# Opening an all-pairs-and-triples product kernel with the groups of two tiles, their factors selected from x by a matmul

## The chip, the cores and the metric

One core of a Trainium2 chip. The metric is the device time of one execution in microseconds (us). Engines: TensorE (PE) multiplies matrices, VectorE (DVE), ScalarE (ACT) and GpSimd (POOL) work elementwise, SyncE (SP) only issues DMA transfers. Each engine runs its own instructions in order; engines wait for one another by semaphores.

## The reference

`x` is 512 x 64 in float32. The features of a row are its 64 values, all 2016 products of two of them, and all 41664 products of three:

```python
pw = x[:, pairs[:, 0]] * x[:, pairs[:, 1]]
tp = x[:, trips[:, 0]] * x[:, trips[:, 1]] * x[:, trips[:, 2]]
feats = jnp.concatenate([x, pw, tp], axis=1)
h = feats @ W + b                      # W is 43744 x 512
hn = (h - mean) * rsqrt(var + 1e-5) * gamma + beta   # over the 512 outputs
return relu(hn)
```

All inputs and the output are float32.

## The kernel before

**Groups.** A triple (i, j, k) is x_i times the pair (j, k). For a fixed i the pairs are the last n of the list of pairs, so the kernel forms the list once, transposed (pairs on the 128 partitions, the 512 rows of x along the free axis), in 16 tiles of 128 pairs. Tile 1 is the end of the list, which every group uses; tile 16 the start. Group i multiplies its tiles with its rows of W on TensorE, and VectorE "drains" the result: `acc += psum * x_i`, one instruction for each of four blocks of 128 rows (line 842). "Group -1" is the pairs themselves, drained with a column of ones. What is left over in rows goes into 36 "packs" at the end.

**Numbers as two halves.** A float32 product is made of three matmuls on rounded (fp32r) halves: hi x hi, lo x hi, hi x lo (lines 899 to 901). ScalarE makes the high half by a copy (line 786 for weights, 750 for the pair tiles), VectorE the low half by a subtraction (815 and 808).

**Units.** The work is a list `UNITS`. A unit of kind "tile" is one tile of weights against one tile of pairs: four blocks of three matmuls, 12 in all. All engines walk the list in the same order: ScalarE casts unit u's weights into a ring of eight slots, VectorE subtracts, TensorE multiplies. VectorE drains a group two units after its last one (`DRAIN_LEAD`), in order with its splits.

**Three stages.** The head (`HEAD`, units 0 to 64, 24 groups one by one, with two sets of four PSUM banks in turn); then 13 joined pairs of groups (`JOINED`), which share matmuls on sums and differences by Strassen-Winograd's scheme with chunks of two tiles ("K" is a chunk's own halves, "S" its sums); then the packs, and the normalisation. `ALONE_GROUPS` is the number of head groups that come first and use only high tiles (11 to 16); `ALONE_END` is the unit after them.

**The pair tiles.** Each tile's factors come from `x_t` (x transposed, in DRAM) by row gathers, DMAs into `left` and `right`: a DMA for each run of pairs with one first member. By `pair_runs` and `even`, tile 16 takes 5 DMAs, tile 15 12, tiles 14 and 13 10 each, tiles 3, 4 and 5 14 each, tile 2 22, tile 1 32. GpSimd multiplies them into `prod` (line 693, `multiply`), makes the four sums of a chunk (703 to 708, `sums_of`) and stores the tile to `p_list` (677, `store`). `CHUNK_ORDER` says in which order chunks are made, before: 8, 7, 6, 1, 2, 3, 4, 5 (chunk c is tiles 2c - 1 and 2c). `BUILD_AT` says before which unit VectorE makes a chunk's low halves; ScalarE makes the high halves `ACT_LEAD` = 2 units earlier in its own order. The halves live in `a_hi` and `a_lo`, six chunks of eight places (0 to 3 for K, 4 to 7 for S). `place_free` (line 475) makes ScalarE wait for `w_used` (units that TensorE has finished) where a place had an earlier user.

**The opening.** ScalarE's queue issues the head's weight loads (`load_head`, line 761) and the right factors of the first two tiles; SP gathers all else (610, 635), then the bias `b` (637) and `x` into `scale` (638). After splitting unit 2, VectorE waits for `acc_in` (b), `x_in` and `scales_ready` (the column of ones, a memset of GpSimd at line 723) before its first drain. GpSimd does four products and four stores, then chunk 6 (two products, four sums, two stores), then the memset and 13 small sums of scale columns (728).

Of the kernel before, what the change touches and what calls it, by code (L numbers as in the profile page):

```python
# [13 lines left out]
P = 128  # L14
# [75 lines left out]


# [57 lines left out]
class Add:  # L149
# [12 lines left out]
          (10, 9), (8, 7), (6, 5), (4, 3), (2, 1), (0, -1)]  # L162
# [59 lines left out]
def plain_group(number, i, lo, hi, slots):  # L222

    n = hi - lo + 1
    load = add_load(f"G{number % 4}", slots, group=i, e=hi, n=n)

    first = 4 * ((number + len(HEAD)) % 2)
    banks = tuple(range(first, first + BT))

    order = list(range(n)) if number < ALONE_GROUPS else list(range(n - 1, -1, -1))  # L230
# [143 lines left out]
for _b in BUILDS:  # L374
# [5 lines left out]
def built_for(unit):  # L380
# [3 lines left out]
    if unit.what == "tile":  # L384
        e = max(unit.tiles)
        return BUILT["T", e] if ("T", e) in BUILT else BUILT["K", (e + 1) // 2]
    kind = "K" if A_SLOT[unit.what] < 4 else "S"
    return max(BUILT[kind, c] for c in range(unit.chunk - unit.width + 1, unit.chunk + 1))
# [3 lines left out]
PRODS = 4  # L392
TWO_SLOTS = 4
# [3 lines left out]
def build(nc, x, x_t, w, b, gamma, beta, out):  # L397
    ctx = ExitStack()
    with ctx:
# [25 lines left out]
        acc_in = sem("acc_in")  # L425
        scales_ready = sem("scales_ready")
# [27 lines left out]
        def tile_place(e):  # L454

            c, k = (e - 1) // 2 - (0 if e <= CAP else 3), 2 * (e % 2)
# [7 lines left out]
        def chunk_place(kind, c):  # L464
            if kind == "S":
                return a_hi[:, c - 1, 4:8, :], a_lo[:, c - 1, 4:8, :]
            c -= 0 if c <= CHUNKS else 3
# [9 lines left out]
        def place_free(kind, n):  # L477
# [4 lines left out]
            return ALONE_END if kind in "KS" and n in (4, 5) else 0  # L482
# [34 lines left out]
        bias = w_raw[:, RAW - 1, :]  # L517
# [34 lines left out]
        for f in range(PT + PACKS):  # L552
# [4 lines left out]
        def prod_count(f):  # L557
            return f + 1
# [12 lines left out]
        def _(sp):  # L571
            def load(n):
# [30 lines left out]
            def gather(f):  # L603
                if f >= GATHER:
                    sp.wait_ge(prod_ready, prod_count(f - GATHER))
                if f == PT:
# [60 lines left out]
        def _(pool):  # L667
            def store(f):
                s = prod_slot(f)
                pool.wait_ge(prod_ready, prod_count(f))  # L670
# [8 lines left out]
            def multiply(f):  # L679
                s = f % GATHER  # L680
                rows = P if f < PT else rows_of_pack(f - PT)
                if f >= PRODS:
                    pool.wait_ge(p_stored[prod_slot(f)], 16 * p_stores(f - PRODS))
                    if f < PT + PRODS:
                        pool.wait_ge(a_ready, BUILT["K", CHUNK_ORDER[f // 2 - 2]] if f // 2 > 3 else BUILT["T", PT + 3 - f // 2 * 2])
                if f in ONES:
                    n = LEAD if f < PT else D - LEAD
                    if f >= GATHER:
# [7 lines left out]
            def sums_of(c):  # L696
                n = S_ORDER.index(c)
                pool.wait_ge(prod_ready, prod_count(2 * CHUNK_ORDER.index(c) + 1))
# [31 lines left out]
            for c in CHUNK_ORDER[3:]:  # L730
# [7 lines left out]
        def _(act):  # L738
# [30 lines left out]
            head = 2  # L769
            for first in range(ACT_LEAD):  # L770
                for kind, n in BUILDS_BEFORE.get(first, []):
                    build_hi(kind, n)
# [23 lines left out]
        def _(dve):  # L796
# [6 lines left out]

            def build_lo(kind, n):
                dve.wait_ge(a_hi_ready, BUILT[kind, n])
# [89 lines left out]
        def _(pe):  # L895
            def three(bank, hi, lo, ring, start, stop, rows=P):
# [84 lines left out]
```

## Time and profile before

| | us |
|---|---|
| median of 3 runs | 902.31 (900.37 to 902.6) |
| the profiled execution | 902.17 |
| its span, first to last instruction | 900.4 |
| TensorE busy (matmuls) | 859.6 |
| VectorE busy | 710.8 |
| ScalarE busy | 314.2 |
| GpSimd busy | 128.1 |

"Busy" is the time in which an engine executes an instruction; issuing a DMA does not count. DMA moved 142.22 MB, at a mean of 158 GB/s. A row of the timeline gives the start in us, the duration in us, the engine, the line, the operation and its operands, and in brackets how long the engine was idle before it and what released it. "SPq" and "ACTq" are an engine's DMA issues.

### The profile page before, as it was taken

How to read it: one execution, taken by the hardware profiler on the slowest of the kernel's cores; microseconds unless marked ns; L12 is line 12 of the kernel's file. 1: busy time of each engine (PE TensorE's matmuls, PEld its weight loads, DVE VectorE, ACT ScalarE, POOL GpSimd, SP SyncE). 2: the span in 40 equal slices, each digit the busy share in tenths (PEclk: the TensorE clock that was granted, in tenths of full speed). 3: DMA queues.
4: the chain of work that ended last, by engine and by line, in shares of the span. 5: the costliest groups of instructions: out<-in, count | busy, mean ns of one | idle time of the engine just before them, and what ended most of it. 6: DMA issues, size and time to landing. Idle time of an engine off the chain costs nothing.

```text
span 900.4 us, 10597 instructions
## 1 busy us (share of the span) xinstructions
PE 859.6 (95%) x3762; PEld 707.6 (79%) x3762; DVE 710.8 (79%) x808; ACT 314.2 (35%) x376; POOL 128.1 (14%) x148
## 2 busy tenths in 40 slices
PE   1699999999999999999999999999999999999996
PEld 1487788888888888888887878888888888888885
DVE  1389976538899989888989999998988988965426
ACT  2133223313233433343333333433333335444321
POOL 2605332000000000000514050320503200000000
PEclk9799999999999999999999999999999999999999
DMA  9656544215032423426683673937539271459801
GB/s 222 207 170 200 175 163 162 67 42 198 13 117 83 153 88 112 134 89 211 218 257 130 240 215 121 324 117 253 167 121 311 91 264 71 130 171 251 215 1 48
DMA packets 75363, 142.22 MB, mean 158 GB/s; under 512 B 9597, under 2 KB 9597, under 8 KB 75309
## 3 DMA queue, kind: packets, MB, share of 16 engines
q1 hardware_dynamic: 62137, 110.46, 39.4%
q10 hardware_dynamic: 9028, 17.50, 6.0%
q0 software_dynamic: 4144, 13.57, 4.0%
q8 instruction: 30, 0.49, 0.2%
q14 instruction: 24, 0.20, 0.1%
HBM read 126.88 MB, written 14.61 MB: 157 GB/s over the span
## 4 chain that ended last, share of the span: by engine, by line
PE 87%; DVE 7%; issue 3%; SPq 1%; POOL 1%; DMA 1%; ACT 0%; DVEq 0%; POOLq 0%
PE psum L899 29%; PE psum L900 29%; PE psum L901 29%; DVE acc L842 2%; DVE w_lo L815 2%; DVE w_raw L832 1%; SPq L610 1%; DMA right<-x_t 1%; DVE a_lo L808 1%; POOL prod L693 0%; SPq L635 0%; POOL p_list L677 0%; ACT w_hi L786 0%; DVE prod L891 0%; POOL sums L703 0%
## 5 line engine op out<-in xcount | busy, mean ns | idle before, releaser
L899 PE MATMUL psum<-w_hi,a_hi 128*128 128x512 f32 x1254 | 490.9, 391 | 33.5 <-DVE w_lo L815 33.4
L900 PE MATMUL psum<-w_lo,a_hi 128*128 128x512 f32 x1254 | 489.2, 390 | 0.0
L901 PE MATMUL psum<-w_hi,a_lo 128*128 128x512 f32 x1254 | 489.1, 390 | 0.0
L786 ACT CAST w_hi<-w_raw 128x1024 fp32r<-128x1024 f32 (+2 forms) x331 | 278.2, 859 | 537.3 <-PE psum L901 223.2
L815 DVE TENSOR_TENSOR w_lo<-w_raw,w_hi 128x1024 fp32r<-128x1024 f32 (+2 forms) x331 | 343.9, 1061 | 54.6 <-ACT w_hi L786 53.6
L899 PEld LDWEIGHTS psum<-w_hi,a_hi 128*128 128x128 f32 x1254 | 236.3, 188 | 86.9 <-DVE w_lo L815 37.7
L901 PEld LDWEIGHTS psum<-w_hi,a_lo 128*128 128x128 f32 x1254 | 236.2, 188 | 49.5
L900 PEld LDWEIGHTS psum<-w_lo,a_hi 128*128 128x128 f32 x1254 | 236.3, 188 | 48.6
L842 DVE SCALAR_TENSOR_TENSOR acc<-psum,scale,acc 128x512 f32<-128x512 f32 x274 | 190.8, 745 | 98.5 <-PE psum L901 98.3
L832 DVE TENSOR_TENSOR w_raw<-w_raw 128x1024 f32<-128x1024 f32 (+1 forms) x124 | 150.7, 1215 | 0.7 <-DMA w_raw<-w 0.6
L693 POOL TENSOR_TENSOR prod<-left,right 128x512 f32<-128x512 f32 (+1 forms) x52 | 73.8, 1425 | 492.0 <-DMA right<-p_list 467.9
L808 DVE TENSOR_TENSOR a_lo<-prod,a_hi 128x1024 fp32r<-128x1024 f32 (+1 forms) x10 | 10.4, 1042 | 23.2 <-POOL scale L723 13.2
L677 POOL DMA_DIRECT2D q_list<-prod x36 | 20.9, 580 | 10.7 <-POOL prod L693 10.1
L703 POOL TENSOR_TENSOR sums<-prod 128x256 f32<-128x256 f32 x6 | 7.2, 1199 | 72.1 <-DVE a_lo L808 72.1
L750 ACT CAST a_hi<-prod 128x1024 fp32r<-128x1024 f32 (+1 forms) x10 | 8.7, 875 | 11.1 <-POOL prod L693 11.1
L808 DVE TENSOR_TENSOR a_lo<-left,a_hi 128x1024 fp32r<-128x1024 f32 (+2 forms) x11 | 12.3, 1122 | 0.0
L750 ACT CAST a_hi<-left 128x1024 fp32r<-128x1024 f32 (+2 forms) x11 | 10.6, 968 | 0.0
L808 DVE TENSOR_TENSOR a_lo<-right,a_hi 128x1024 fp32r<-128x1024 f32 x8 | 9.8, 1220 | 0.0
L879 DVE TENSOR_TENSOR acc<-psum,acc 128x512 f32<-128x512 f32 x4 | 2.7, 687 | 8.4 <-PE psum L901 8.4
L750 ACT CAST a_hi<-sums 128x1024 fp32r<-128x1024 f32 x6 | 6.3, 1049 | 8.2 <-POOL sums L708 8.2
L677 POOL DMA_DIRECT2D p_list<-prod x16 | 9.1, 569 | 0.0
L750 ACT CAST a_hi<-right 128x1024 fp32r<-128x1024 f32 x8 | 8.4, 1047 | 0.0
(28 smaller groups left out, 47.0 us busy)
## 6 DMA issues: line engine op xcount, KB each, us to landing
w_raw<-w SPq DMA_DIRECT2D x16, 1536.0 KB, 9.1
w_raw<-w SPq DMA_DIRECT2D x12, 1024.0 KB, 6.4
w_raw<-w SPq DMA_DIRECT2D x14, 768.0 KB, 5.7
w_raw<-w SPq DMA_DIRECT2D x8, 1280.0 KB, 7.5
q_list<-prod POOLq DMA_DIRECT2D x35, 256.0 KB, 3.5
w_raw<-w ACTq DMA_DIRECT2D x10, 512.0 KB, 4.4
left<-q_list SPq DMA_DIRECT2D x9, 512.0 KB, 6.3
p_list<-prod POOLq DMA_DIRECT2D x16, 256.0 KB, 2.9
```

Source lines behind the costliest of these rows:

```text
L610: sp.dma_start(dst, src).then_inc(gathered[f % GATHER], 16)
L677: pool.dma_start(dst, src).then_inc(p_stored[s], 16)
L693: nc.gpsimd.tensor_tensor(prod[0:rows, prod_slot(f), :], left[0:rows, s, :], right[0:rows, s, :], ALU.mult).then_inc(prod_ready, 1)
L750: last = nc.scalar.copy(hi, src)
L786: nc.scalar.copy(w_hi[0:rows, unit.ring:unit.ring + unit.width, :], w_raw[0:rows, unit.raw:unit.raw + unit.width, :]).then_inc(hi_ready, 1)
L808: last = nc.vector.tensor_tensor(lo, src, hi.bitcast(F32), ALU.subtract)
L815: nc.vector.tensor_tensor(w_lo[0:rows, unit.ring:unit.ring + unit.width, :], w_raw[0:rows, unit.raw:unit.raw + unit.width, :], w_hi[0:rows ...
L832: nc.vector.tensor_tensor(to, first, second, ALU.subtract).then_inc(t_ready, 1)
L842: nc.vector.scalar_tensor_tensor(out=acc[:, at.m, :], in0=psum[:, at.bank, :], scalar=scale[:, at.m, at.column:at.column + 1], in1=acc[:, ...
L899: nc.tensor.matmul(psum[:, bank, :], hi, wh, start=start, stop=False, skip_group_check=True)
L900: nc.tensor.matmul(psum[:, bank, :], hi, wl, start=False, stop=False, skip_group_check=True)
L901: return nc.tensor.matmul(psum[:, bank, :], lo, wh, start=False, stop=stop, skip_group_check=True)
```

## The change

- **The head's order.** First the nine groups of two and three tiles (39 down to 31, units 0 to 21), which use tiles 1 to 3; then the groups on tiles 13 to 16 (groups -1, 0, 1, 2, 3, 4, units 22 to 34; `ALONE_END` is 35); then the groups of four and five tiles (30, 29, 28, 26, 25, 24), and tile 11 of group 8: 22 groups, 63 units. `JOINED` swaps (10, 9) to (9, 10) and (8, 7) to (7, 8), so the single tiles 11 of group 9 and 11, 12 of group 7 move from the head into those pairs' "E" units; tile 11 of group 8 moves the other way.
- **Tiles 1 and 2** are no longer gathered. The host passes `sel`, a 64 x 512 matrix of zeros and ones; four plain float32 matmuls of `sel` with `x_t` give the left and right factors of both tiles in PSUM. ScalarE copies the right factor to SBUF, VectorE multiplies, copies (high half) and subtracts (low half).
- **The order of tiles** is now 1, 2, then chunks 2, 8, 7, 3, 4, 5, 6, with new `BUILD_AT` times. Tiles 13 to 16 take the places of S5 and S6, which wait (`place_free`) for `ALONE_END` units to be used.
- **SP** issues `x_t`, the gathers of tiles 3 and 4, `x`, `b`, then the rest. **ScalarE's queue** issues `sel` and the first head load, the others after the first copy. **GpSimd** sets the column of ones first, then makes S1's sums, stores tiles 1 and 2, does chunk 2, then the 13 scale sums, then tiles 16 to 13.

```diff
+SELECTED = 2
+def selections():
+    sel = np.zeros((D, SELECTED * 2 * P), np.float32)
+    for f in range(SELECTED):
+        for p0, rows, j, k in pair_runs(PT - 1 - f):
+            for r in range(rows):
+                sel[j, f * 2 * P + p0 + r] = 1.0
+                sel[k + r, f * 2 * P + P + p0 + r] = 1.0
+    return sel
...
-          (10, 9), (8, 7), (6, 5), (4, 3), (2, 1), (0, -1)]
+          (9, 10), (7, 8), (6, 5), (4, 3), (2, 1), (0, -1)]
...
-HEAD = [(g, ALONE[g], tiles_of(g)) for g in (-1, *range(GROUPS)) if g in ALONE and ALONE[g] <= tiles_of(g)]
-HEAD[:2] = [(-1, PT - 1, PT), HEAD[1], (-1, ALONE[-1], PT - 2)]
+SMALL = [(g, 1, tiles_of(g)) for g in range(GROUPS - 1, -1, -1) if g not in ALONE]
+FIRST = sum(n <= 3 for _, _, n in SMALL)
+_alone = [(g, ALONE[g], tiles_of(g)) for g in (-1, *range(GROUPS)) if g in ALONE and ALONE[g] <= tiles_of(g)]
+HEAD = SMALL[:FIRST] + [h for h in _alone if h[1] > CAP]
 ALONE_GROUPS = len(HEAD)
-HEAD += [(g, 1, tiles_of(g)) for g in range(GROUPS - 1, -1, -1) if g not in ALONE]
+HEAD += SMALL[FIRST:] + [h for h in _alone if h[1] <= CAP]
...
-CHUNK_ORDER = [8, 7, 6, 1, 2, 3, 4, 5]
+CHUNK_ORDER = [1, 2, 8, 7, 3, 4, 5, 6]
...
-BUILDS = [("T", PT - n) for n in range(4)]
-for _c in S_ORDER:
+BUILDS = [("first", 1), ("first", 2), ("S", 1), ("K", 2), ("S", 2)] + [("T", PT - n) for n in range(4)]
+for _c in S_ORDER[2:]:
...
-BUILD_AT = {("T", PT): 0, ("T", PT - 1): 1, ("T", PT - 2): 3, ("T", PT - 3): 4,
-            ("K", 6): ALONE_END - 5, ("S", 6): ALONE_END - 3,
-            ("K", 1): ALONE_END - 1, ("S", 1): ALONE_END + 2, ("K", 2): ALONE_END + 6, ("S", 2): ALONE_END + 9,
-            ("K", 3): ALONE_END + 12, ("S", 3): ALONE_END + 15, ("K", 4): ALONE_END + 24, ("S", 4): ALONE_END + 27,
-            ("K", 5): ALONE_END + 34, ("S", 5): ALONE_END + 37}
+BUILD_AT = {("S", 1): 4, ("K", 2): 6, ("S", 2): 8,
+            ("T", PT): 12, ("T", PT - 1): 14, ("T", PT - 2): 16, ("T", PT - 3): 18,
+            ("K", 3): 22, ("S", 3): 24, ("K", 4): 27, ("S", 4): 29, ("K", 5): 32,
+            ("S", 5): ALONE_END + 2, ("K", 6): ALONE_END + 5, ("S", 6): ALONE_END + 7}
...
-            c, k = (e - 1) // 2 - (0 if e <= CAP else 3), 2 * (e % 2)
+            c, k = (e - 1) // 2, 2 * (e % 2)
+            if e > CAP:
+                c, k = c - 2, k + 4
...
-            return ALONE_END if kind in "KS" and n in (4, 5) else 0
+            return ALONE_END if kind == "S" and n in (5, 6) else 0
...
@@ sync: the opening
-            for f in range(2):
-                for dst, src in gather_left(f):
-                    sp.dma_start(dst, src).then_inc(gathered[f], 16)
+            sp.dma_start(x_at, x_t).then_inc(start_in[0], 16)
             gather(2)
+            gather(3)
+            sp.dma_start(scale[:, :, 0:D], x.rearrange("(m p) d -> p m d", p=P)).then_inc(x_in, 16)
             sp.dma_start(bias, b.to_broadcast([P, OUT])).then_inc(acc_in, 16)
-            sp.dma_start(scale[:, :, 0:D], x.rearrange("(m p) d -> p m d", p=P)).then_inc(x_in, 16)
-            for f in range(3, PT):
+            for f in range(GATHER, PT):
                 gather(f)
...
@@ gpsimd: the opening
-            for f in range(4):
-                multiply(f)
-            for f in range(4):
-                store(f)
-            tiles_and_sums(CHUNK_ORDER[2])
             nc.gpsimd.memset(scale[:, :, ONE:ONE + 1], 1.0).then_inc(scales_ready, 1)
+            sums_of(1)
+            store(0)
+            store(1)
+            tiles_and_sums(2)
             pool.wait_ge(scales_ready, 1)
             pool.wait_ge(x_in, 16)
...
-            for c in CHUNK_ORDER[3:]:
+            for f in range(4, 8):
+                multiply(f)
+            for f in range(4, 8):
+                store(f)
+            for c in S_ORDER[2:]:
                 tiles_and_sums(c)
...
@@ scalar: the opening, and in the loop over units after build_hi
+            act.dma_start(sel_at, sel).then_inc(start_in[1], 16)
             load_head(0)
-            for dst, src in gather_right(0):
-                act.dma_start(dst, src).then_inc(gathered[0], 16)
-            load_head(1)
-            for dst, src in gather_right(1):
-                act.dma_start(dst, src).then_inc(gathered[1], 16)
+                if u < SELECTED:
+                    act.wait_ge(selected, u + 1)
+                    nc.scalar.copy(right[:, u, :], psum[:, SELECT_BANK + 2 * u + 1, :]).then_inc(factor_copied, 1)
...
@@ vector: build_first(u) for u = 0 and 1, ahead of split_lo(u)
+            def build_first(f):
+                dve.wait_ge(factor_copied, f + 1)
+                to = prod[:, prod_slot(f), :]
+                nc.vector.tensor_tensor(to, psum[:, SELECT_BANK + 2 * f, :], right[:, f, :], ALU.mult).then_inc(first_prod, 1)
+                dve.wait_ge(first_prod, f + 1)
+                hi, lo = tile_place(f + 1)
+                src = to.rearrange("p (v b) -> p v b", v=2)
+                nc.vector.tensor_copy(hi, src).then_inc(first_hi, 1)
+                dve.wait_ge(first_hi, f + 1)
+                nc.vector.tensor_tensor(lo, src, hi.bitcast(F32), ALU.subtract).then_inc(a_ready, 1)
...
@@ tensor: before the first unit
+            pe.wait_ge(start_in[0], 16)
+            pe.wait_ge(start_in[1], 16)
+            for c in range(2 * SELECTED):
+                last = nc.tensor.matmul(psum[:, SELECT_BANK + c, :], w_raw[0:D, 2 * CHUNKS - 1, c * P:(c + 1) * P], x_at, start=True, stop=True)
+                if c % 2:
+                    last.then_inc(selected, 1)
```

## Rows read from the trace of the kernel before

**Rows 1.** The page: busy time (us, share, instructions); granted clock in 40 slices.

```profile
PE 859.6 (95%) x3762; PEld 707.6 (79%) x3762; DVE 710.8 (79%) x808; ACT 314.2 (35%) x376; POOL 128.1 (14%) x148
...
PEclk9799999999999999999999999999999999999999
```

**Rows 2.** What TensorE waited for (us in total, times, longest us), whole span.

```profile
PE psum L899 <- DVE w_lo L815: 33.4, 8, 19.4
```

**Rows 3.** The timeline of TensorE, opening and head.

```profile
19.39 0.79 PE L899 MATMUL psum<-w_hi,a_hi 128*128 128x512 f32 x1 [19.39 <-DVE w_lo L815]
...
22.42 0.39 PE L900 MATMUL psum<-w_lo,a_hi 128*128 128x512 f32 x1
...
38.15 0.79 PE L899 MATMUL psum<-w_hi,a_hi 128*128 128x512 f32 x1 [8.97 <-DVE w_lo L815]
...
42.88 0.40 PE L901 MATMUL psum<-w_hi,a_lo 128*128 128x512 f32 x1
...
75.04 0.50 PE L899 MATMUL psum<-w_hi,a_hi 128*128 128x512 f32 x1 [1.66 <-DVE w_lo L815]
```

**Rows 4.** The timeline of VectorE, opening and head.

```profile
18.65 0.69 DVE L815 TENSOR_TENSOR w_lo<-w_raw,w_hi 128x512 fp32r<-128x512 f32 x1 [8.01 <-ACT w_hi L786]
...
36.80 0.69 DVE L808 TENSOR_TENSOR a_lo<-prod,a_hi 128x512 fp32r<-128x512 f32 x1 [13.23 <-POOL scale L723]
...
46.08 2.73 DVE L842 SCALAR_TENSOR_TENSOR acc<-psum,scale,acc 128x512 f32<-128x512 f32 x4 [1.84 <-PE psum L901]
...
59.60 1.21 DVE L808 TENSOR_TENSOR a_lo<-prod,a_hi 128x1024 fp32r<-128x1024 f32 x1
...
86.35 4.43 DVE L815 TENSOR_TENSOR w_lo<-w_raw,w_hi 128x512 fp32r<-128x512 f32 x2
```

**Rows 5.** The timeline of ScalarE and its queue, head.

```profile
21.78 0.41 ACTq L761 DMA_DIRECT2D w_raw<-w  x1
...
45.30 1.04 ACT L750 CAST a_hi<-prod 128x1024 fp32r<-128x1024 f32 x1
46.25 0.62 ACT L786 CAST w_hi<-w_raw 128x512 fp32r<-128x512 f32 x1
```

**Rows 6.** The timeline of SP's queue, opening.

```profile
0.74 3.70 SPq L635 DMA_DIRECT2D left<-x_t  x9
...
8.95 0.39 SPq L637 DMA_DIRECT2D w_raw<-b  x1
...
20.62 5.63 SPq L610 DMA_DIRECT2D left<-x_t  x16
```

**Rows 7.** The DMA issues (count, KB each, median us from issue to landing).

```profile
w_raw<-w ACTq DMA_DIRECT2D x3, 256.0 KB, 3.0
...
w_raw<-b SPq DMA_DIRECT2D x1, 256.0 KB, 7.9
```

**Rows 8.** The timeline of GpSimd, opening and head.

```profile
20.37 1.30 POOL L693 TENSOR_TENSOR prod<-left,right 128x512 f32<-128x512 f32 x1 [2.50 <-DMA right<-x_t]
...
32.53 0.72 POOL L703 TENSOR_TENSOR sums<-prod 128x256 f32<-128x256 f32 x1
...
36.67 3.01 POOL L728 TENSOR_TENSOR scale<-scale 128x4 f32<-128x4 f32 x13
...
87.68 2.54 POOL L693 TENSOR_TENSOR prod<-left,right 128x512 f32<-128x512 f32 x2
```

**Rows 9.** Stretches: length, then busy us and instructions by engine, granted clock, DMA share, GB/s.

```profile
0.00:16.85 16.85, 0.00 (x0) 0.00 (x0) 0.69 (x1) 2.09 (x3) 3.46 (x8) 1.00 0.88 213
34.00:36.00 2.00, 0.00 (x0) 0.00 (x0) 0.00 (x0) 0.00 (x0) 1.92 (x4) 0.50 0.38 94
200.00:300.00 100.00, 100.00 (x443) 82.78 (x442) 87.87 (x111) 33.48 (x41) 0.00 (x0) 1.00 0.31 105
480.00:490.00 10.00, 9.29 (x40) 7.04 (x39) 10.00 (x12) 4.38 (x5) 3.43 (x4) 1.00 0.22 85
530.00:540.00 10.00, 8.28 (x36) 6.20 (x35) 10.00 (x6) 4.08 (x5) 7.37 (x8) 1.00 0.58 207
```

More of the change, by code:

```diff
@@ L87, in pair_runs @@
     return out
+SELECTED = 2
+def selections():
+    import numpy as np
+    sel = np.zeros((D, SELECTED * 2 * P), np.float32)
[5 more added lines that the diff above has]
+    return sel
 CHUNKS = 6
@@ L228, in plain_group @@
     banks = tuple(range(first, first + BT))
-    order = list(range(n)) if number < ALONE_GROUPS else list(range(n - 1, -1, -1))
+    order = list(range(n)) if lo > 1 else list(range(n - 1, -1, -1))
     for k in order:
@@ L373 @@
 BUILDS_BEFORE = {}
-for _b in BUILDS:
+for _b in BUILDS[SELECTED:]:
     BUILDS_BEFORE.setdefault(BUILD_AT[_b], []).append(_b)
@@ L385, in built_for, with build @@
         e = max(unit.tiles)
-        return BUILT["T", e] if ("T", e) in BUILT else BUILT["K", (e + 1) // 2]
+        return BUILT["first", e] if e <= SELECTED else BUILT["T", e] if ("T", e) in BUILT else BUILT["K", (e + 1) // 2]
     kind = "K" if A_SLOT[unit.what] < 4 else "S"
-    return max(BUILT[kind, c] for c in range(unit.chunk - unit.width + 1, unit.chunk + 1))
+    return max(BUILT[kind, c] if (kind, c) != ("K", 1) else BUILT["first", 2] for c in range(unit.chunk - unit.width + 1, unit.chunk + 1))
 GATHER = 4
 PRODS = 4
+SELECT_BANK = BT - 4 * (len(HEAD) % 2)
 TWO_SLOTS = 4
 ACT_LEAD = 2
-def build(nc, x, x_t, w, b, gamma, beta, out):
+def build(nc, x, x_t, sel, w, b, gamma, beta, out):
     ctx = ExitStack()
@@ L425, in build @@
         acc_in = sem("acc_in")
+        start_in = [sem("start_in_x"), sem("start_in_sel")]
+        selected = sem("selected")
+        factor_copied = sem("factor_copied")
+        first_prod = sem("first_prod")
+        first_hi = sem("first_hi")
         scales_ready = sem("scales_ready")
@@ L515, in parts_of @@
             return [(hi, lo, sums[:] if kind == "S" else halves(prod_two(n)))]
-        bias = w_raw[:, RAW - 1, :]
+        bias, x_at, sel_at = w_raw[:, RAW - 1, :], w_raw[0:D, CHUNKS - 1, :], w_raw[0:D, 2 * CHUNKS - 1, :]
+        first_places = {CHUNKS - 1, 2 * CHUNKS - 1}
         def result(m):
@@ L551, in build @@
         _sum = [0] * GATHER
-        for f in range(PT + PACKS):
+        for f in range(SELECTED, PT + PACKS):
             _sum[f % GATHER] += 16 * (len(gather_left(f)) + len(gather_right(f)))
@@ L557, in prod_count @@
         def prod_count(f):
-            return f + 1
+            return f - SELECTED + 1
         TWO_DONE = []
@@ L580, in load @@
                     sp.wait_ge(drained, BT)
+                if first_places & set(at.slots):
+                    sp.wait_ge(selected, SELECTED)
                 if at.after_t:
@@ L603, in gather @@
             def gather(f):
-                if f >= GATHER:
+                if f >= GATHER + SELECTED:
                     sp.wait_ge(prod_ready, prod_count(f - GATHER))
+                elif f >= GATHER:
+                    sp.wait_ge(first_prod, SELECTED)
                 if f == PT:
@@ L669, in store @@
                 s = prod_slot(f)
-                pool.wait_ge(prod_ready, prod_count(f))
+                if f < SELECTED:
+                    pool.wait_ge(first_prod, f + 1)
+                else:
+                    pool.wait_ge(prod_ready, prod_count(f))
                 if f < PT:
@@ L684, in multiply @@
                     if f < PT + PRODS:
-                        pool.wait_ge(a_ready, BUILT["K", CHUNK_ORDER[f // 2 - 2]] if f // 2 > 3 else BUILT["T", PT + 3 - f // 2 * 2])
+                        c = CHUNK_ORDER[f // 2 - 2]
+                        pool.wait_ge(a_ready, BUILT["first", 2] if c == 1 else BUILT["T", 2 * c - 1] if c > CHUNKS else BUILT["K", c])
                 if f in ONES:
                     n = LEAD if f < PT else D - LEAD
-                    if f >= GATHER:
+                    if f < PT:
+                        pool.wait_ge(first_prod, SELECTED)
+                    else:
                         pool.wait_ge(prod_ready, prod_count(f - GATHER))
@@ L697, in sums_of @@
                 n = S_ORDER.index(c)
-                pool.wait_ge(prod_ready, prod_count(2 * CHUNK_ORDER.index(c) + 1))
+                if c == 1:
+                    pool.wait_ge(first_prod, SELECTED)
+                else:
+                    pool.wait_ge(prod_ready, prod_count(2 * CHUNK_ORDER.index(c) + 1))
                 if n:
@@ L761, in load_head @@
                 act.dma_start(w_raw[:, at.slots[0]:at.slots[-1] + 1, :], src).then_inc(w_landed[at.kind], 16)
+            act.dma_start(sel_at, sel).then_inc(start_in[1], 16)
             load_head(0)
-            for dst, src in gather_right(0):
-                act.dma_start(dst, src).then_inc(gathered[0], 16)
-            load_head(1)
-            for dst, src in gather_right(1):
-                act.dma_start(dst, src).then_inc(gathered[1], 16)
[L769 to L772, printed above, removed]
+            head = 1
             for u, unit in enumerate(UNITS):
@@ L802, in after @@
                 dve.wait_ge(ln_step, steps[0])
+            def build_first(f):
[8 more added lines that the diff above has]
+                nc.vector.tensor_tensor(lo, src, hi.bitcast(F32), ALU.subtract).then_inc(a_ready, 1)
             def build_lo(kind, n):
-                dve.wait_ge(a_hi_ready, BUILT[kind, n])
+                dve.wait_ge(a_hi_ready, BUILT[kind, n] - SELECTED)
                 last = None
@@ L850, in _ @@
                     build_lo(kind, n)
+                if u < SELECTED:
+                    build_first(u)
                 split_lo(u)
@@ L970 @@
         "x_t": np.ascontiguousarray(r_x.T),
+        "sel": selections(),
         "w": np.ascontiguousarray(L0_rec_W),
```

1 line of the change is left out of this document (removed).

## The prediction

> **What bounds the kernel now.** I read the page first, then what TensorE waited for, then the opening in order of time on each engine. TensorE is busy for 95% of the span [rows 1], and wherever it runs freely it starts 443 matmuls in 100 us, 0.226 us each [rows 9]. The other engines have room. The number of matmuls on weights (3762) is the same after the change, since the tiles are only dealt out differently: pairs (9, 10) and (7, 8) take one tile more each, the head two fewer. So only the time in which TensorE does not run at that pace can move. It waits 33.4 us in all, always for the low halves of the weights [rows 2]. Of that 0.71 and 1.72 us lie near 485 and 535 us [rows 9], so 31.0 us lie in the head: 19.4 before the first matmul, 8.97 before 38.15 us, the rest in short gaps such as the 1.66 us at 75 us [rows 3]. Beside this the matmuls run at half pace twice: 7 steps from 19.39 to 22.42 us take 3.03 us where 7 x 0.226 is 1.6, and 11 steps from 38.15 to 42.88 take 4.73 where 2.5 is due [rows 3]. In the second stretch the granted clock is 0.50 (1.2 GHz), after an engine that had stood still for 9 us [rows 9]. That is 3.7 us more. **The opening costs 34.7 us** over a kernel that would start at zero and never pause. The change is worth 34.7 less the same sum for the new opening.
>
> Why the 9 us gap: VectorE stood for 13.2 us until GpSimd had set the column of ones in `scale` [rows 4], which GpSimd does only after six products, four sums and six stores. The first wait, 19.4 us, is for products whose factors are gathered row by row: nine gathers cost SP 3.70 us just to issue [rows 6].
>
> **The new opening, step by step.** A unit is 12 matmuls, 2.71 us; in DVE order a weight split is 0.69 [rows 4], four drains 2.73, a build of a whole chunk 1.21. I number units as the new head does (39: units 0, 1; 38: 2, 3; 37: 4, 5; 36: 6, 7; 35: 8, 9 ...).
>
> Transfers of `x_t` and `sel`, 128 KB each and first on their queues, are issued at 0.75 us. The nearest row is 3.0 us for 256 KB on ACT's queue [rows 7]; for half the bytes on an empty queue I take 2.3, so TensorE starts at 3.0 (the cover named below makes either value free). The four selecting matmuls are plain F32, which this trace does not have. Below: 0.226 each, as a fast one. Above: this kernel makes a product of two F32 operands from three matmuls, at half pace 0.43 each [rows 3], thus 1.3; I take 1.3, as the engine comes from standing still. Two are done at 5.6, four at 8.2. *By the Trainium skill ("FP8 and Floating Point Precision", TensorE Precision Notes) true FP32 takes four passes; by it they would end near 6.4 and 9.9, which the next paragraph shows to be hidden; no row here shows it.*
>
> ScalarE copies the factor (0.62), issues the next three head loads (3 x 0.41) and casts the first weights (0.62), till 8.3 [rows 5]. VectorE's three operations for tile 1 (0.69 each plus a wait) end at 8.5, the split at 9.3: unit 0 starts at 9.3. The same for tile 2 gives unit 1 at 12.2. GpSimd's four sums take 0.72 each [rows 8], from 10.1 to 13.1; ScalarE then builds S1 ahead of the cast of unit 2 (1.04 + 0.62 [rows 5]), the split ends at 15.4, so unit 2 runs from 15.4 to 18.2.
>
> Now the new late one. After the split of unit 2 VectorE waits for `x` and `b`. `scales_ready`, which it waited for before, is now set at once, but SP issues `x` and `b` behind `x_t` and 28 gathers for tiles 3 and 4. Nine issues took 3.70 us and sixteen 5.63 [rows 6], 0.35 to 0.41 each; with 0.41 the 28 take 11.5 and `b` is issued near 13.5. From there to landing: 3.0 us for a like size on a quiet queue, 7.9 in the crowd of the old opening [rows 7]; so 16.5 to 21.5. By bytes: 213 GB/s until 16.85 us, when the old `b` landed, is 3.6 MB [rows 9]; the new queues hold 3.65 MB up to it (x_t and sel 0.25, four head loads 2.0, gathers 1.0, x and b 0.4), so 17. I take 18. Behind that wait in VectorE's order stand the split of unit 3, four drains, the low half of S1, the split of unit 4: 0.69 + 2.73 + 1.21 + 0.69 = 5.3. Unit 3 starts at 18.7, unit 4 at 23.3; every us that `b` is later is a us of the kernel. Whatever went before (unit 0 at 9.3 or 11, half clock or not) is covered by this wait up to about 3 us.
>
> From 23.3: units 4 and 5 to 28.7. VectorE: split 5, drains of group 38, K2, split 6 by 28.4, in time. Units 6 and 7 to 34.15; VectorE drains group 37 from 29.0 to 31.7, builds S2 till 32.9, splits unit 8 by 33.6, in time by 0.5. But GpSimd multiplies four tiles there (30 to 35 us). In this trace two products of 2.54 us [rows 8] ran in the time of two splits that took 4.43 instead of 1.28 [rows 4], 3.15 more. Drains (one operand in PSUM) kept 2.73 beside other GpSimd work. *The Trainium skill ("SBUF — State Buffer", Who interferes with whom) makes it an exclusive lock between a two-input VectorE operation and a GpSimd one; by it the clash could be as long as four products, 5 us, less where drains lie beside them.* Between 0 and 2.6 us of stall I take 1.3: unit 8 starts at 35.5, a loss of 35.5 - 8 x 2.71 = **13.8**. For the pairs of products that follow, which cost 2.6 us of gaps before (31.0 - 19.4 - 8.97), I take 0.8, because the long groups of four tiles come sooner and chunks are asked for late (0 to 2.6).
>
> **A wait that the change adds.** The places of tiles 13 to 16 are those of S5 and S6. ScalarE builds S5 two units ahead, at its unit 35, and waits there for `w_used` 35: TensorE must have finished all of units 0 to 34. Behind that wait in ScalarE's order stands the cast of unit 35's weights, so TensorE has nothing to run. After the end of unit 34: S5 0.95, cast 0.62 [rows 5], split 0.69. And VectorE's drains of group 3 (unit 33) stand behind the split of unit 35, whose banks they free: 0.7 more. Stall 3.0. Then VectorE does the rest of the drains, split 36, four drains of group 4, the low half of S5, split 37: this ends at 10.05 after unit 34, where unit 37 is due at 3.0 + 2 x 2.71 = 8.4: 1.65 more. In sum **4.65**, near 112 us. The bounds are 2.3 (drains and S5 hidden) and 7 (a clash with the products that GpSimd makes then). Before, the same `place_free` wait came 24 units after the last user and cost nothing.
>
> Edits that cost nothing: eight drains fewer in the head (5.5 us of VectorE, which is not the end there); `sel` from the host; scale sums moved behind tile 4 (3.01 us of GpSimd [rows 8], due at unit 63); the loads of the first pair now wait for the last five-tile group, but by my count land 3 us before they are due (0 to 1.5 if that cover is gone). The end of the kernel, chunks and packs, is unchanged.
>
> Sum: 13.8 + 0.8 + 4.65 = 19.25 against 34.7, 15.5 us gained. The profiled execution took 902.17 us (902.31 is the median, so no correction): **886.7 us**.
>
> **Rivals.**
> 1. The clock falls again. The trace shows half clock after 9 us of standing still, and none after 1.66 us [rows 3, 9]; the new 3.0 us lies between. Price: 2.25 us as at 38.15, up to twice that if it also falls after the selecting matmuls and the cover is short: 889 to 891. *The Trainium skill ("TensorE: Matmul & The Clock Gate", HAM oscillation) describes just this re-throttling in gaps.* 20%.
> 2. A clean opening: `b` lands in 3 us (16.6), no clash with products: 1.4 + 1.3 + 0.8 less, 883.2. For it: fewer bytes of gathers; against: the DMA engines were 88% busy over the first 16.85 us of the old opening, the two empty us at its start included [rows 9]. 15%.
> 3. Not faster: the wait for `x` and `b` takes the place of the old 9 us gap. It decides once `b` lands after 18 + 15.5 = 33.5 us; landing at 38 gives 907. For it: the same VectorE instruction was held till 36.8 us [rows 4], and 28 issues plus a crowded queue stand ahead. Against: that holder was GpSimd, and 7.9 us is the longest lag seen. 4%.
> 4. The block at unit 35 does not bite, because ScalarE's order is not what I read: 882. 6%.
>
> The forecast keeps 55%. Range: rivals 1, 2 and 4 at their middle, with `b` 1.5 to 3 us off: **881 to 892**. A measurement here tells 0.3% (2.7 us) from no change. Faster by more 94%, within it 3%, slower 3%: rival 3 is nearly all of the last two.
>
> **What would show it.** First F32 matmul near 3 us; first weight matmul near 9.3; VectorE's wait after the third split ending near 18; unit 4 near 23.3; a gap of 3 us at about 110 us put down to ScalarE's cast of S5, then one of 1.6; the second half-clock stretch gone or short. Wrong if the 9 us gap is still there under another releaser, or if the gaps in the pairs (2.4 us) grow.

## The result and the profile after

The changed kernel takes 893.45 us (median of 4, 891.5 to 893.7) against 901.34: ratio 0.9908, 95% interval 0.9885 to 0.9931. The forecast was 886.7, range 881 to 892: the direction is right, but half of the gain is missing. The profiled execution was 891.5 us, span 889.4, which is 10.7 us under the one of before and 4.8 above the forecast; the other three took about 2 us more.

The page after, as in [rows 1]:

```profile
PE 866.2 (97%) x3770; PEld 709.2 (80%) x3770; DVE 713.0 (80%) x805; ACT 313.4 (35%) x377; POOL 132.9 (15%) x146
...
PEclk9999999999999999999999999999999999999999
```

What TensorE waited for, as in [rows 2]: 33.4 us have become 15.9.

```profile
PE psum L956 <- DVE w_lo L863: 8.7, 9, 1.9
PE psum L949 <- DMA w_raw<-sel: 4.1, 1, 4.1
PE psum L956 <- DVE acc L890: 3.1, 1, 3.1
```

TensorE's timeline after, each resumption after a gap (compare [rows 3]):

```profile
4.11 7.16 PE L949 MATMUL psum<-w_raw 64*128 64x512 f32 x8 [4.11 <-DMA w_raw<-sel]
11.20 0.79 PE L956 MATMUL psum<-w_hi,a_hi 128*128 128x512 f32 x1
...
21.09 0.50 PE L956 MATMUL psum<-w_hi,a_hi 128*128 128x512 f32 x1 [1.81 <-DVE w_lo L863]
...
38.30 0.50 PE L956 MATMUL psum<-w_hi,a_hi 128*128 128x512 f32 x1 [0.58 <-DVE w_lo L863]
...
102.53 0.50 PE L956 MATMUL psum<-w_hi,a_hi 128*128 128x512 f32 x1 [0.87 <-DVE w_lo L863]
...
116.84 0.47 PE L956 MATMUL psum<-w_hi,a_hi 128*128 128x512 f32 x1 [3.13 <-DVE acc L890]
...
123.69 0.50 PE L956 MATMUL psum<-w_hi,a_hi 128*128 128x512 f32 x1 [1.15 <-DVE w_lo L863]
...
201.09 0.50 PE L956 MATMUL psum<-w_hi,a_hi 128*128 128x512 f32 x1 [0.94 <-DVE w_lo L863]
```

The 9 us gap and its half-clock stretch are gone. But the first weight matmul comes at 11.2, not 9.3; unit 2 (21.09) waits; the gap before unit 35 is there (116.84), with a second one two units on (123.69); and there is a gap of its own in the first pair, before its third unit (unit 65, 201.09).

**A ledger.** Waits leave out slow matmuls. A better measure is the *lag*: a free run starts 60 matmuls in 13.60 us, so matmul n should start at n x 0.22665 us, and its start less that is what TensorE has lost so far. All 3762 start times are in both traces:

| lag at (us) | before | forecast for after | after |
|---|---|---|---|
| first weight matmul | 19.4 | 9.3 | 11.2 |
| past unit 8 | | 13.8 | 16.7 |
| before unit 35 | | 14.6 | 18.3 |
| past unit 37 | | 19.25 | 23.2 |
| the head done, first pair running | 36.2 | 19.25 | 25.0 |
| last matmul | 40.3 | | 29.4 |

The lag at the last matmul falls by 10.9 us, as much as the span of the profiled execution; the tail behind the last matmul is the same (7.25 us). The opening took 2.9 us more than forecast, the later products 0.9, the first pair 1.8, the block at unit 35 0.2, and the gaps in the pairs 0.2 more than before: 6.0 in sum. Against that the old opening was 1.5 us worse than I had summed. That leaves 4.5 us, the difference between the 15.45 of the forecast and 10.9. The other three executions, at 893.3 to 893.7, hold 2 us more, which this trace does not show.

### The profile page after: what moved, and what is told of

Read it like the earlier page. It is cut to its first block, busy times and chain, and to the rows that moved or that the text cites. A ratio compares the mean times of both kernels' runs of the same rounds, so it can differ in the third digit from the quotient of the medians.

```text
span 889.4 us, 10550 instructions
## 1 busy us (share of the span) xinstructions
PE 866.2 (97%) x3770; PEld 709.2 (80%) x3770; DVE 713.0 (80%) x805; ACT 313.4 (35%) x377; POOL 132.9 (15%) x146
## 4 chain that ended last, share of the span: by engine, by line
PE 88%; DVE 7%; issue 2%; POOL 1%; ACT 1%; DMA 0%; ACTq 0%; DVEq 0%; POOLq 0%
PE psum L956 29%; PE psum L957 29%; PE psum L958 29%; DVE acc L890 2%; DVE w_lo L863 2%; DVE w_raw L880 1%; PE psum L949 1%; DVE a_lo L856 1%; ACT w_hi L823 0%; POOL sums L741 0%; DMA w_raw<-sel 0%; POOL sums L746 0%; POOL sums L744 0%; POOL sums L742 0%; ACTq L802 0%
## 5 line engine op out<-in xcount | busy, mean ns | idle before, releaser
L956 PEld LDWEIGHTS psum<-w_hi,a_hi 128*128 128x128 f32 x1254 | 235.9, 188 | 67.6 <-DVE w_lo L863 18.6
L890 DVE SCALAR_TENSOR_TENSOR acc<-psum,scale,acc 128x512 f32<-128x512 f32 x266 | 185.1, 743 | 91.7 <-PE psum L958 90.0
L880 DVE TENSOR_TENSOR w_raw<-w_raw 128x1024 f32<-128x1024 f32 (+1 forms) x124 | 153.0, 1234 | 4.7 <-DMA w_raw<-w 4.6
L709 POOL DMA_DIRECT2D q_list<-prod x36 | 20.9, 581 | 10.7 <-POOL prod L728 10.1
L741 POOL TENSOR_TENSOR sums<-prod 128x256 f32<-128x256 f32 x6 | 9.5, 1575 | 56.9 <-DVE a_lo L856 44.9
L949 PE MATMUL psum<-w_raw 64*128 64x512 f32 x8 | 7.2, 1073 | 4.1 <-DMA w_raw<-sel 4.1
```

What stands on the lines that cost most here:

```text
L709: pool.dma_start(dst, src).then_inc(p_stored[s], 16)
L880: nc.vector.tensor_tensor(to, first, second, ALU.subtract).then_inc(t_ready, 1)
L890: nc.vector.scalar_tensor_tensor(out=acc[:, at.m, :], in0=psum[:, at.bank, :], scalar=scale[:, at.m, at.column:at.column + 1], in1=acc[:, ...
L949: last = nc.tensor.matmul(psum[:, SELECT_BANK + c, :], w_raw[0:D, 2 * CHUNKS - 1, c * P:(c + 1) * P], x_at, start=True, stop=True)
L956: nc.tensor.matmul(psum[:, bank, :], hi, wh, start=start, stop=False, skip_group_check=True)
```

## The experiments

Each run was timed beside the kernel before, which took 901.56 us beside runs 1 to 4, 902.31 beside 5, 6, 7 and 9, and 902.52 beside 8 and 10. A single edit of 1 to 2 us is not told from the changed kernel by its times (892.6, six runs from 890.9 to 896.4); there the verdict rests on the start times of the trace.

**1. The changed kernel again.** No edit.

> The changed kernel, nothing altered, for a second trace. Its profiled execution took 891.5 us at a mean granted clock of 0.998, the other three 893.3 to 893.7 at 0.994 to 0.997. Theory A (the clock falls in the gap at unit 35 in most executions): a trace of about 893.5 us shows a half-clock stretch after 113 us, with matmuls 0.43 us apart for some 4 us, and no other new loss. Rival B (the 2 us come from somewhere else, a later landing of x_t and sel or more gaps in the pairs): no half-clock matmuls after unit 2, and the start of unit 0 or the gaps near 470 and 520 us differ by 2 us.

Measured 892.59, ratio 0.9899 (0.9881 to 0.9917); the traced execution 896.35. Stretches of this trace (columns as in [rows 9]): behind the gap at unit 35, and behind one of 2.03 us near 524 us:

```profile
118.90:123.90 5.00, 4.97 (x15) 3.97 (x16) 5.00 (x8) 1.53 (x3) 0.00 (x0) 0.66 0.98 375
...
525.74:529.80 4.06, 4.06 (x11) 3.18 (x12) 4.06 (x4) 1.57 (x2) 1.67 (x2) 0.58 0.34 129
```

And the same places in the first trace of the changed kernel:

```profile
116.84:121.80 4.96, 4.96 (x22) 4.12 (x23) 4.96 (x8) 1.50 (x3) 0.00 (x0) 1.00 1.00 370
522.45:526.50 4.05, 4.05 (x17) 3.22 (x18) 4.05 (x4) 2.32 (x3) 1.67 (x2) 1.00 0.34 129
```

Fifteen matmuls against 22, eleven against 17: the granted clock fell to half (1.2 GHz) for part of each stretch, eight matmuls came 0.43 us apart, and TensorE fell 1.6 us behind. It fell in the opening too: unit 1 was done 0.9 us sooner than in the first trace, which made the gap before unit 2 2.83 us instead of 1.97; unit 2 started at 21.09 all the same, the clock fell behind the gap, and past unit 8 the lag was 2.1 us more.

So theory A is right that the clock falls at unit 35, and wrong on what that costs. While TensorE ran at half pace VectorE caught up, and the second gap of the block, 1.31 us before unit 37, is not in this trace. Over the whole block the lag grows by 5.04 us here and by 4.84 in the first trace, a difference of 0.2. The lag at the last matmul is 34.2 against 29.4. Of these 4.8 us the opening holds 2.1, unit 35 0.2, larger gaps in the pairs before 480 us about 1.0 (rival B's kind of loss), and the fall behind the gap near 524 us 1.5.

Over all traces with the 3.29 us gap at unit 35 the clock fell in four of seven; behind the one of 2.03 to 2.06 us at 518 to 526 us, in five of eight; behind one of 2.03 us near 473 us in this trace it did not. In the first trace, the one after which the ledger is drawn, it fell nowhere. An execution without a trace shows only its mean granted clock: of the ten of the changed kernel in its two timings, five were at 0.993 to 0.995 and took 893.1 to 896.4 us, five at 0.997 to 0.999 and took 890.9 to 893.7.

**2. S5 late.**

```diff
-            ("S", 5): ALONE_END + 2, ("K", 6): ALONE_END + 5, ("S", 6): ALONE_END + 7}
+            ("S", 5): ALONE_END + 9, ("K", 6): ALONE_END + 13, ("S", 6): ALONE_END + 17}
```

> S5 is built 7 units later, K6 8, S6 10 later, so ScalarE no longer waits for the end of unit 34. Theory A: the gaps before units 35 and 37 (3.29 + 1.31 + 0.24 = 4.8 us) go, and with them the chance that the clock falls there (2 us in most executions): 893.5 - 4.8 - 2 = 886.7, or 888.7 if the clock has nothing to do with it. Rival: the low half of S5 or S6 or GpSimd's sums stall TensorE at their new places, and 2 us or more come back: 889 to 891.

Measured 889.28, ratio 0.9857 (0.9837 to 0.9876), 3.3 us under the changed kernel beside it. By the start times the lag at matmul 900 is 4.6 us lower (20.45 against 25.03); of that 2.1 is lost again in the pairs, 1.5 of it by a fall of the clock behind the gap at 518 us, which the first trace of the changed kernel does not have. In its start times both gaps are gone: the lag goes from 17.4 before unit 30 to 18.6 past unit 40, all of it the 1.03 us gap near 103 us that was there before, where the changed kernel went to 23.2. Nothing came back later in the head. The block is what the prediction said it was, and avoidable. The 2 us that the expectation had added for the clock are not there, as run 1 explains.

**3. The kernel before with the ones first.**

```diff
@@ gpsimd
+            nc.gpsimd.memset(scale[:, :, ONE:ONE + 1], 1.0).then_inc(scales_ready, 1)
             for f in range(4):
                 multiply(f)
...
             tiles_and_sums(CHUNK_ORDER[2])
-            nc.gpsimd.memset(scale[:, :, ONE:ONE + 1], 1.0).then_inc(scales_ready, 1)
```

> The kernel before with a single line moved: GpSimd sets the column of ones first instead of after chunk 6. Theory A: the 9.1 us gap at 29 to 38 us and the half-clock stretch behind it (2.2 us) go, and the new holder of VectorE is b, landed by 17, long before it is asked for: 901.5 - 11.3 = 890, as fast as the whole change. Rival B: chunk 6's place or the products of tiles 13 and 14 hold TensorE in the same spot, and 4 us or less are gained (897 or more).

Measured 891.7, ratio 0.9889 (0.9874 to 0.9904). One moved line gives what the whole change gives. TensorE's waits, whole span, and VectorE's timeline where it stood for 13.23 us in [rows 4]:

```profile
PE psum L899 <- DVE w_lo L815: 23.8, 7, 18.7
```

```profile
23.43 0.68 DVE L815 TENSOR_TENSOR w_lo<-w_raw,w_hi 128x512 fp32r<-128x512 f32 x1
26.44 2.73 DVE L842 SCALAR_TENSOR_TENSOR acc<-psum,scale,w_raw 128x512 f32<-128x512 f32 x4 [2.32 <-PE psum L901]
29.08 0.68 DVE L808 TENSOR_TENSOR a_lo<-prod,a_hi 128x512 fp32r<-128x512 f32 x1
```

The drains now follow TensorE, not GpSimd, and no gap of TensorE is left there: the lag is 20.8 from unit 5 on and 24.7 at the end of the head, against 25.0 in the changed kernel. Selecting the first tiles starts TensorE 7.5 us sooner (11.2 against 18.7), and by the end of the head nothing is left of that.

**4. Tile 11 of group 8 ahead of group 24.**

```diff
-HEAD += SMALL[FIRST:] + [h for h in _alone if h[1] <= CAP]
+HEAD += SMALL[FIRST:-1] + [h for h in _alone if h[1] <= CAP] + SMALL[-1:]
```

> The changed kernel with tile 11 of group 8 ahead of group 24 in the head instead of behind it, so that the slots of the first pair's first loads are free five units earlier. Theory A: the gap of 1.10 us before the first pair's first unit and the 0.44 us two units on (1.65 us of lag with their restarts) come from the load of B11, which waits for the last five-tile group: both go, 893.5 - 1.6 = 891.9. Rival B: they come from VectorE's drains of two groups that end one unit apart, and stay, or grow by the same amount elsewhere: 893 to 894.

Measured 892.5, ratio 0.9888 (0.9871 to 0.9905): no difference by the times. In the trace both gaps at the first pair are gone: the lag is 26.52 from unit 40 on and still 26.53 at matmul 900, where the changed kernel loses 1.84 more. This trace had the clock fall at unit 35 and in the opening, which hides it in the time. The edit frees slots earlier (theory A) and moves the drains of two groups apart (rival B) at once. VectorE's timeline tells the two apart, first in the changed kernel, then in this run:

```profile
188.18 1.23 DVE L880 TENSOR_TENSOR w_raw<-w_raw 128x1024 f32<-128x1024 f32 x1 [4.63 <-DMA w_raw<-w]
...
192.08 2.73 DVE L890 SCALAR_TENSOR_TENSOR acc<-psum,scale,acc 128x512 f32<-128x512 f32 x4 [1.54 <-issue]
...
197.19 2.72 DVE L890 SCALAR_TENSOR_TENSOR acc<-psum,scale,acc 128x512 f32<-128x512 f32 x4
199.82 1.21 DVE L863 TENSOR_TENSOR w_lo<-w_raw,w_hi 128x1024 fp32r<-128x1024 f32 x1
```

```profile
185.00 2.72 DVE L890 SCALAR_TENSOR_TENSOR acc<-psum,scale,acc 128x512 f32<-128x512 f32 x4
...
193.21 1.22 DVE L880 TENSOR_TENSOR w_raw<-w_raw 128x1024 f32<-128x1024 f32 x1 [3.69 <-DMA w_raw<-w]
```

In the changed kernel the load was there at 188.2, and VectorE stood idle once more, for 1.54 us, until TensorE had finished group 24's last unit (it starts unit 62 at 191.8). From 192.08 to 201.03 VectorE never pauses: group 24's drains, a split, an addition, group 8's drains, the split of unit 65. That is 9.0 us, against 8.2 for TensorE's three units. In this run group 8's drains come at 185.00, ahead of all this; the load is there 1.7 us later relative to TensorE (193.21, with 3.3 us more lag), and there is no gap. So the cause is rival B's, the two groups' drains one unit apart, although rival B expected the gap to stay. The gap lies before the pair's third unit, not before its first as the expectation has it.

**5. Bias first.** SP issues b and x ahead of the 28 gathers.

```diff
@@ sync, behind the transfer of x_t
+            sp.dma_start(bias, ...); sp.dma_start(scale[:, :, 0:D], ...)
             gather(2)
             gather(3)
-            sp.dma_start(scale[:, :, 0:D], ...); sp.dma_start(bias, ...)
```

> The changed kernel with b and x issued by SP right behind x_t, ahead of the 28 gathers. The prediction's step: VectorE is held for b behind its third split until about 18 us, so issuing it 12 us earlier starts unit 4 up to 3 us sooner: 893 - 3 = 890. Theory A (in the trace of the changed kernel the third and fourth split follow each other without a wait, so b holds nobody): 0 to 1 us slower, as the gathers of tiles 3 and 4 are issued 1 us later: 893 to 894, unit 2 still at 21.1 us.

Measured 891.71, ratio 0.9886 (0.9869 to 0.9904), unit 2 at 21.10, lag past unit 8 16.66 against 16.67. b does not hold the opening of the changed kernel, although the prediction's chain hung on it.

**6. S1 late.**

```diff
-BUILD_AT = {("S", 1): 4, ("K", 2): 6, ("S", 2): 8,
+BUILD_AT = {("S", 1): 7, ("K", 2): 8, ("S", 2): 10,
```

> The changed kernel with S1 built before unit 7 instead of 4, K2 before 8, S2 before 10. Theory A (unit 2 is late because ScalarE casts S1, and waits for GpSimd's sums, ahead of the weights of unit 2): unit 2 follows unit 1 at once, at about 18.5 us instead of 21.1, and the lag at unit 9 falls by 2 to 3 us: 890 to 891. The next holder is then b: its landing shows as VectorE's idle time before the first drain. Rival B: VectorE has the same amount of work before unit 8, so the 2 us come back at units 6 to 10: 893.

Measured 891.87, ratio 0.9882 (0.9861 to 0.9903). Unit 2 starts at 19.69 right behind unit 1, and past unit 10 the lag is 15.0 instead of 16.7. Its time is no better: the clock fell twice later in this trace, which cost 0.2 us at unit 35 and 1.5 near 522 us. VectorE's timeline of this run shows what is then the next holder:

```profile
18.93 2.72 DVE L863 TENSOR_TENSOR w_lo<-w_raw,w_hi 128x512 fp32r<-128x512 f32 x1 [2.17 <-DMA w_raw<-b]
```

b lands just before 18.9 us, where the prediction had 18. The size was right, the place in the chain was not.

**7. Tile 3's product first.** GpSimd multiplies tile 3 before the sums of chunk 1.

```diff
+            multiply(2)
             sums_of(1)
             store(0)
             store(1)
-            tiles_and_sums(2)
+            multiply(3); sums_of(2); store(2); store(3)
```

> The changed kernel with GpSimd multiplying tile 3 before the sums of chunk 1, in the time in which it stands idle until 12.7 us. Theory A (products of GpSimd and two-input operations of VectorE hold each other up): the product of tile 3 no longer lies beside the splits of units 2 and 3 (3.24 us for two instead of 1.28), unit 2 starts 0.5 to 1 us earlier, total 892 to 892.5. Rival B: the gather of tile 3 lands after 12.6 us, so the sums and S1 start later, and unit 2 with them: 893.5 to 895.

Measured 891.21, ratio 0.9884 (0.9866 to 0.9902). The splits of units 2 and 3 and GpSimd's work beside them, first in the changed kernel, then in this run:

```profile
12.70 0.97 POOL L741 TENSOR_TENSOR sums<-prod 128x256 f32<-128x256 f32 x1 [11.85 <-DVE prod L844]
13.63 1.18 POOL L742 TENSOR_TENSOR sums<-prod 128x256 f32<-128x256 f32 x1
...
16.79 1.05 ACT L791 CAST a_hi<-sums 128x1024 fp32r<-128x1024 f32 x1 [4.38 <-POOL sums L746]
...
17.96 2.52 POOL L728 TENSOR_TENSOR prod<-left,right 128x512 f32<-128x512 f32 x2
...
18.40 3.24 DVE L863 TENSOR_TENSOR w_lo<-w_raw,w_hi 128x512 fp32r<-128x512 f32 x2 [3.04 <-ACT w_hi L823]
```

```profile
18.40 2.39 DVE L867 TENSOR_TENSOR w_lo<-w_raw,w_hi 128x512 fp32r<-128x512 f32 x2 [3.04 <-ACT w_hi L827]
...
18.43 1.82 POOL L728 TENSOR_TENSOR prod<-left,right 128x512 f32<-128x512 f32 x1 [0.46 <-DMA right<-x_t]
```

With the product of tile 3 out of the way, the split of unit 2 is no longer held, and unit 2 starts at 19.15 instead of 21.09; part is lost again at unit 4, and 1.0 us is left past unit 10. Where they still meet, at unit 3, the two splits together take 2.39 us instead of 1.28 and the product of tile 4 takes 1.82 instead of 1.27, as theory A says.

**8. Selection with rounded operands.** ScalarE rounds x_t and sel into two free ring slots, TensorE selects from them.

```diff
+            act.wait_ge(start_in[0], 16)
+            nc.scalar.copy(w_hi[0:D, 6, :], x_at).then_inc(rounded, 1)
+            act.wait_ge(start_in[1], 16)
+            nc.scalar.copy(w_hi[0:D, 7, :], sel_at).then_inc(rounded, 1)
...
-                ... nc.tensor.matmul(psum[:, SELECT_BANK + c, :], w_raw[0:D, 2 * CHUNKS - 1, ...], x_at, ...)
+                ... nc.tensor.matmul(psum[:, SELECT_BANK + c, :], w_hi[0:D, 7, ...], w_hi[0:D, 6, :], ...)
```

> The changed kernel with x_t and sel first rounded to fp32r by ScalarE, so that the four selecting matmuls are of the rounded kind; it leaves out the low part of the factors of tiles 1 and 2, and its numbers are less exact for that. In the changed kernel each plain F32 matmul takes 1.71 us (two records of 0.85) and the engine is at half clock until 16.2 us. Theory A (four passes for plain F32, at half clock): the four take 0.43 us each, 1.7 instead of 6.9 us, behind two casts of about 0.5 us; the first weight matmul comes at 8.5 to 9.2 us instead of 11.2, as VectorE's chain is then the longer one; how much of the 2 to 2.7 us survives to unit 9 depends on the next holder, b near 18.5 us: total 891 to 892. Rival B (the form of the matmul costs nothing, and the transfers and waits do): first weight matmul at 11 or later.

Measured 891.87, ratio 0.9879 (0.9865 to 0.9892). TensorE's timeline (the rows of the changed kernel are above):

```profile
4.90 2.07 PE L953 MATMUL psum<-w_hi 64*128 64x512 f32 x4 [4.90 <-ACT w_hi L810]
9.30 0.80 PE L960 MATMUL psum<-w_hi,a_hi 128*128 128x512 f32 x1 [2.33 <-DVE w_lo L868]
```

Four matmuls in 2.07 us against eight records in 7.16. The rounded ones start 0.43 us apart and the records of the plain ones 0.85, two to a matmul: at the same half pace plain F32 costs four times the rounded form, 1.71 us each. First weight matmul at 9.3 instead of 11.2: 1.9 us of the late start. Past unit 8 the lag is 2.3 us lower; again b is the next holder (VectorE is released by it at 18.79).

**9. All four edits** (2, 4, 6 and 7).

> The changed kernel with S5 late, tile 11 ahead of group 24, S1 late and tile 3's product first, all four. If the losses are separate, as the lag of TensorE behind a free run says: 893 - 4.8 - 1.6 - 2.5 - 0.5, and about 1 us less for clock falls = 882.5. If they share one cause (VectorE's room in the head), 886 or more.

Measured 882.72 (882.55 to 883.02), ratio 0.9787 (0.9769 to 0.9804): 10 us under the changed kernel and 19.6 under the kernel before, as expected. Its waits:

```profile
PE psum L960 <- DVE w_lo L867: 4.9, 7, 1.4
PE psum L953 <- DMA w_raw<-sel: 4.3, 1, 4.3
```

The lag is 16.6 at the end of the head and 20.8 at the end. The four edits alone took 1.7, 1.0, 4.8 and 1.8 us off it, 9.3 in sum; together they take off 8.4, as 0.8 comes back in gaps between units 10 and 35. So the losses are all but separate. No gap is over 1.6 us, the clock fell nowhere in this trace, and the four runs lie within 0.5 us, where those of the changed kernel spread over 5.

**10. The packs' products spread out**, on top of the four edits.

```diff
-PACK_TIME = {6 + n: range(6 * n, 6 * n + 6) for n in range(PACKS // 6)}
+PACK_TIME = {3 + n: range(4 * n, 4 * n + 4) for n in range(PACKS // 4)}
```

> The kernel with all four edits, and the 36 products of the packs made four to a pair over nine pairs instead of six over six. Theory A (the gaps near 462 and 517 us come from GpSimd's bursts of six products holding VectorE's two-input operations when VectorE has little room): shorter bursts in the same places, gaps of 4.2 us in the pairs fall to 2 or less: 882.7 - 2 = 880.7. Rival B (any product beside a pair's additions costs the same wherever it lies): no difference, 882 to 883. Rival C: gathers between the loads of early pairs delay those loads, and new gaps of several us appear after 300 us: 884 or more.

Measured 885.83, ratio 0.982 (0.9806 to 0.9835), 3 us worse. TensorE's largest gap, and the two engines at it:

```profile
375.70 0.50 PE L960 MATMUL psum<-w_hi,a_hi 128*128 128x512 f32 x1 [3.29 <-DVE w_lo L867]
```

```profile
366.69 2.31 DVE L884 TENSOR_TENSOR w_raw<-w_raw 128x1024 f32<-128x1024 f32 x1
...
370.63 2.29 DVE L884 TENSOR_TENSOR w_raw<-w_raw 128x512 f32<-128x512 f32 x1
...
371.06 1.31 POOL L728 TENSOR_TENSOR prod<-left,right 128x512 f32<-128x512 f32 x1
```

The gaps near 462 and 517 us did go (the lag grows by 0.0 from matmul 1860 on), but a burst now falls among the earlier, smaller chunks, and with four products there TensorE loses 3.45 us and the clock falls behind it. VectorE's addition of 128 x 512 takes 2.29 us beside a product, where operations of that size take 0.69 alone. VectorE is busy without a pause from 365.6 us on, so it is not a load that came late: rival C had the place and the time, but not the cause. The collision is real. That where the burst falls decides, and not how many products it has, is my reading: the one run moved both.

## Why the prediction missed

Step by step, in its own order:

The range was missed by the median, 893.45, and not by the profiled execution, 891.5: the 4.8 us of the latter are the steps below, and the 2 us on top of them are in executions without a trace.

- **What bounds the kernel now: right.** Only TensorE's lag could move. Its sum for the old opening, 34.7, was 36.2 by the start times: a wait as printed ends with the modelled end of a matmul (8.97 for 9.13, 1.66 for 1.81), and the step behind each gap is 0.1 to 0.4 us long as well.
- **Arrival of x_t and sel: 3.0 forecast, 4.1 measured.** I took 2.3 us from issue to landing, less than the row's 3.0 for twice the bytes; from the issue at 0.75 to the start of the matmuls it was 3.35.
- **The F32 matmul: 1.3 forecast, 1.71 measured.** The four passes of the Trainium skill ("FP8 and Floating Point Precision", TensorE Precision Notes) agree with the trace in time: eight records of 0.85 us for four matmuls, each record as long as two rounded ones (run 8). The price by the page was in the text and was set aside because the wait for b was to cover it.
- **The cover: this is the step that failed.** "Whatever went before is covered by this wait up to about 3 us" looked only at b. Behind tile 2's product stands a chain of four: GpSimd's sums (12.70 to 16.77, stretched by VectorE from 2.9 to 4.1 us), ScalarE's cast of S1 (16.79), the cast of unit 2's weights, its split (18.40, held up by two products). It was worked out to 15.4 for unit 2, 3.3 us ahead of the start that b allowed unit 3, and each of its terms then came out late: 1.1 from the transfer, 1.6 from the passes, 1.2 and 1.9 from collisions. At 21.1 it had passed by 2 us the time at which b lands (18.9 in run 6). Unit 4 started at 26.7 instead of 23.3, 3.4 us late, of which the smaller collision at unit 8 gave 0.4 back; the rest, 2.9, stayed to the end. Runs 5 and 6 show it from both sides: moving b changes nothing, moving S1 frees 1.7 us and brings b into sight at 18.9.
- **The collision at unit 8** (1.3 forecast, 0.9 measured, of a worst case of 2.6) and the later products (0.8 forecast, 1.7 measured): the mechanism is right, the second size low.
- **The block at unit 35: right in place and price**, 4.65 forecast, 4.84 measured, in both of its parts (3.0 and 1.65 against 3.29 and 1.31). The sum is nearer than the parts, which is luck; and the second part, ending "at 10.05", adds up to 10.3 from its own terms. It was the part read from the code alone, by asking who is queued behind a wait.
- **The first pair: 0 forecast (0 to 1.5), 1.84 measured.** The prediction asked only whether the loads were in time, and they did not hold TensorE. What it left out is that tile 11 of group 8, moved into the head behind group 24, puts the drains of groups 24 and 8 one unit apart, which fills VectorE for 9.0 us (run 4).
- **The clock (rival 1, 20%): it happens**, behind gaps of 2.0 to 3.4 us, though not behind each. I had priced it as the exception. Where it follows a gap it costs 1.5 to 1.7 us, unless a later gap hides it, as at unit 35 (0.2). That it makes the 2 us between the profiled execution and the other three is likely, since two of these three have a granted clock of 0.994 against 0.998, but the third has 0.997 at 893.7 us, and none was traced. This part stays open.

Had the question "what does one moved line do" been asked of the 9 us gap, the prediction would have had its best check: the wait was on a memset of 0.1 us that stood behind 35 us of other work, and run 3 shows that this alone is worth 10 us.

## What to carry to other kernels

Before a reordering is made to close a gap, look at what the waiting instruction waits for and move that alone; here one moved line did as well as the whole reordering. When a step is said to be covered, write down the slack of every chain that ends at the cover, add the errors of all its terms, and call it cover only if that sum is smaller. A wait for "all earlier work done" on an engine that also feeds the next unit stalls the engine it waits for, however short the work behind it is.

## What the hardware showed that was not expected

- The clock falls to half after much shorter gaps than the 9 us of the old opening: behind a gap of 2.0 us near 520 us in five of eight traces, with eight matmuls at half pace and 1.6 us of lag. Whether it falls differs between executions of one kernel: the traced ones of the changed kernel took 891.5 us where it never fell and 896.35 where it fell three times (about 1 us of the difference is in larger gaps). Such a fall can cost next to nothing where another engine was to be late soon after: at unit 35 it made up for the gap that would have followed.
- Behind 7.16 us of plain F32 matmuls on 64 rows TensorE still ran at half pace: the first 11 weight matmuls came 0.43 us apart, until 16.2 us; in the kernel before the pace rose 2.8 us after the first matmul [rows 3]. With the four rounded selecting matmuls and a pause of 2.3 us it rose 4.3 us after the first weight matmul.
- VectorE's copy of 128 x 512 from float32 to fp32r takes 0.43 us, where a subtraction of the same size takes 0.69 [rows 4]. From the changed kernel:

```profile
9.24 0.43 DVE L848 CAST a_hi<-prod 128x512 fp32r<-128x512 f32 x1
```
